# Second attention: VectorE computes some banks of exponentials, and the output tiles of two head groups are gathered into one

## What was changed

In steps 6, 7, 8 and 14 of every group of 18 of the second attention, one head of four is taken from ScalarE, whose instruction then covers 512 columns in place of 1,024. VectorE turns that bank of scores into the integer bits of a power of two (`take`), and later, for two banks at a time (1,024 columns), corrects the fraction by a polynomial in six operations (`power_op`). TensorE multiplies the two results of a set apart, at the end of pairs 8 and 9 of the group (`held_product`), and leaves that head out of the step's own products. TensorE waits for `taken` as well before it writes the bank again.

In both attentions the settled output of the two head groups goes without gaps into one tile (`gathered`), which is transposed once in place of twice, and `mix` makes one product for each tile in place of two, with weights in plain order.

```diff
+def gather(nc, ends, turned, recip, gathered, gp):
+    used = turned.rearrange("p (n r) -> p n r", r=32)[:, :, 0:2 * W9].rearrange("p n (s r) -> p n s r", r=W9)
+    ends.after(nc.vector.reciprocal(recip, used[:, :, :, D]))
+    blocks = turned.shape[1] // 32
+    ends.mark(nc.vector.tensor_tensor(gathered[:, :, gp, :, :], used[:, :, :, 0:D],
+                                      recip.rearrange("p n (s o) -> p n s o", o=1).broadcast_to([P, blocks, 2, D]), ALU.mult))
...
-            fill("mix", b - 1, 1, 3, 4)
+            fill("mix", b - 1, 1, 4)
...
+GROUP_STEPS = 18
+TAKES = {6: 2, 7: 3, 8: 0, 14: 1}
+POWER_SETS = ((0, 2), (2, 4))
+POWER_AT = ((5, 5, 5, 6, 6, 7), (8, 8, 8, 9, 9, 9))
+HELD_OUT = (8, 9)
...
+POWER_OPS = 6
...
+        held, bits = (t[:, :, :, :].bitcast(F32).rearrange("p z n t -> p (z n t)") for t in s["early"])
+        fraction = s["ext"][0]
...
-                        nc.scalar.activation(probs[t % RING][:, 2 * pair:2 * pair + 2, :],
-                                             scores[unit % SLOTS][:, :, :], ACT.Exp).then_inc(expd, 1)
+                        heads = [h for h in kept_heads(t) if h // 2 == pair]
+                        nc.scalar.activation(probs[t % RING][:, heads[0]:heads[-1] + 1, :],
+                                             scores[unit % SLOTS][:, heads[0] % 2:heads[-1] % 2 + 1, :], ACT.Exp).then_inc(expd, 1)
...
-                    nc.vector.transpose(on[e % ENDS][:, :], t[:, :]).then_inc(on_rdy, 1)
+                    gather(nc, ends, t[:, :], recip[:, :, :], s["gathered"][hf][:, :, :, :, :], gp)
+                    if gp == 1:
+                        ends.wait()
+                        nc.vector.transpose(on[hf][:, :], s["gathered"][hf][:, :, :, :, :].rearrange("p n g s d -> p (n g s d)")).then_inc(on_rdy, 1)
...
+                def take(t):
+                    h = TAKES.get(t % GROUP_STEPS)
+                    if h is None or t >= S:
+                        return
+                    unit = 2 * t + h // 2
+                    at = HALF * list(TAKES).index(t % GROUP_STEPS)
+                    dve.wait_ge(scored, unit + 1)
+                    nc.vector.tensor_scalar(bits[:, at:at + HALF].bitcast(U32), scores[unit % SLOTS][:, h % 2, :],
+                                            BITS_PER_E, BITS_OF_ONE, ALU.mult, ALU.add).then_inc(taken, 1)
+
+                def power_op(g, j, k):
+                    first, last = (HALF * n for n in POWER_SETS[j])
+                    y, out, m = bits[:, first:last], held[:, first:last], fraction[:, 0:last - first]
+                    if k == 0:
+                        dve.wait_ge(taken, len(TAKES) * g + POWER_SETS[j][1])
+                        if g > 0:
+                            dve.wait_ge(pv_done, GROUP_STEPS * g)
+                        ins = nc.vector.tensor_scalar(m.bitcast(U32), y.bitcast(U32), FRACTION, ONE, ALU.bitwise_and, ALU.bitwise_or)
+                    elif k == 1:
+                        ins = nc.vector.tensor_scalar(y.bitcast(U32), y.bitcast(U32), EXPONENT, None, ALU.bitwise_and)
+                    elif k < POWER_OPS - 1:
+                        power.wait()
+                        ins = nc.vector.scalar_tensor_tensor(out, m if k == 2 else out, QUARTIC[k - 2], m, ALU.add, ALU.mult)
+                    else:
+                        power.wait()
+                        ins = nc.vector.scalar_tensor_tensor(out, out, QUARTIC[k - 2], y, ALU.add, ALU.mult)
+                    power.mark(ins)
...
+                    take(2 * pair)
                     for n, kind, at, hf, piece, pieces in pieces_at(pair):
...
+                    take(2 * pair + 1)
+                    group, place = divmod(pair, GROUP_STEPS // 2)
+                    for j in range(2):
+                        for k in range(POWER_OPS):
+                            if POWER_AT[j][k] == place and group < 2 * B:
+                                power_op(group, j, k)
+                            elif POWER_AT[j][k] == place + GROUP_STEPS // 2 and group > 0:
+                                power_op(group - 1, j, k)
...
+                            pe.wait_ge(expd, unit + 1)
+                            h = TAKES.get(unit // 2 % GROUP_STEPS)
+                            if h is not None and h // 2 == unit % 2:
+                                pe.wait_ge(taken, taken_count(unit // 2))
...
-                        for h in range(G):
+                        for h in kept_heads(t):
...
+                def held_product(g, j):
+                    b, gp = divmod(g, 2)
+                    pe.wait_ge(powered, POWER_OPS * (2 * g + j + 1))
+                    for n in range(*POWER_SETS[j]):
+                        r = list(TAKES)[n]
+                        h, (gs, kt, _, _, _) = TAKES[r], plan[GROUP_STEPS * gp + r][2][0]
+                        nc.tensor.matmul(o_ps[32 * h:32 * h + 2 * W9, :],
+                                         vt[b % 2][:, kt, gp, h, W9 * gs:W9 * gs + 2 * W9], held[:, HALF * n:HALF * n + HALF],
+                                         start=False, stop=False, tile_position=(0, 32 * h))
...
-                        pe.wait_ge(on_rdy, ENDS * b + 2 + hf + 1)
-                        for t in (2 * piece, 2 * piece + 1):
-                            for gp in range(2):
-                                ins = by_columns(nc, side_tiles[:, t, :], on[2 * gp + hf][:, t * P:(t + 1) * P],
-                                                 s["wo_x1"][:, gp, :], start=gp == 0, stop=gp == 1)
+                        pe.wait_ge(on_rdy, 2 * b + hf + 1)
+                        for t in range(HT):
+                            ins = by_columns(nc, side_tiles[:, t, :], on[hf][:, t * P:(t + 1) * P], s["wo_x1"][:, :])
...
+                    for j in range(2):
+                        group, place = divmod(pair - HELD_OUT[j], GROUP_STEPS // 2)
+                        if place == 0 and 0 <= group < 2 * B:
+                            held_product(group, j)
```

More of the change, by code:

```diff
@@ L20 @@
 I32 = mybir.dt.int32
+U32 = mybir.dt.uint32
 ALU = mybir.AluOpType
@@ L177, in build @@
         for name in ("x_first", "x_second", "x_rest", "cn_zeroed", "cn_in", "zeroed", "made", "stored00", "stored01", "stored02",
-                     "stored03", "stored10", "stored11", "wo_in", "w1_in", "wo_zero", "ext_kept"):
+                     "stored03", "stored10", "stored11", "wo_in", "w1_in", "ext_kept"):
             s[name] = ctx.enter_context(nc.semaphore(name))
@@ L190, in build @@
                 "fc_t": sb0("fc_t", [P, FC, P]), "proj_t": sb0("proj_t", [P, FC, C]),
-                "wo_x": sb0("wo_x", [P, 2, C]), "wo_x1": sb0("wo_x1", [P, 2, C]),
+                "wo_x": sb0("wo_x", [P, C]), "wo_x1": sb0("wo_x1", [P, C]),
                 "head_of": sb0("head_of", [P, KN], BF16),
-                "on": [sb0(f"on{e}", [P, HALF]) for e in range(4)],
+                "on": [sb0(f"on{hf}", [P, HALF]) for hf in range(2)],
+                "gathered": [sb0(f"gathered{hf}", [P, HALF // 32, 2, 2, D]) for hf in range(2)],
                 "xs1": sb0("xs1", [P, BT, C]),
@@ L386, in _ @@
                     pool.wait_ge(headed, d + 2)
-                pool.memset(s["wo_x1"][:, :, :], 0.0)
-                pool.memset(s["wo_x"][:, :, :], 0.0).then_inc(s["wo_zero"], 1)
                 pool.memset(s["cn"]["w3"][:, :], 0.0).then_inc(s["cn_zeroed"], 1)
@@ L846, in side_fills @@
         if b < B:
-            fill("mix", b, 0, 26, 27)
+            fill("mix", b, 0, 27)
         if 0 < b < B:
@@ L936, in _ @@
                 load_pair(sp, s, 0, 0, 1, staged[1])
-                sp.wait_ge(s["wo_zero"], 1)
                 for name, slots, wait in (("L0_attn_w_out", s["wo_x"], s["wo_in"]), ("L1_attn_Wo", s["wo_x1"], s["w1_in"])):
[L939 to L943, removed]
+                    by_slot = a[name].rearrange("(u j d) c -> j u d c", u=4, j=G)
+                    for j in range(G):
+                        sp.dma_start(slots[32 * j:32 * j + 32, :], by_slot[j]).then_inc(wait, 16)
                 for n, name in enumerate(("L0_attn_b_out", "L1_attn_bo")):
@@ L1030, in end @@
                     t = turn[e % 2]
-                    used = t[:, :].rearrange("p (n r) -> p n r", r=32)[:, :, 0:2 * W9].rearrange("p n (s r) -> p n s r", r=W9)
+                    gp, hf = divmod(e % ENDS, 2)
                     dve.wait_ge(pv_done, STEP_END * e + STEP_END)
@@ L1036, in end @@
                     dve.wait_ge(o_free, e + 1)
-                    ends.after(nc.vector.reciprocal(recip[:, :, :], used[:, :, :, D]))
-                    ends.after(nc.vector.tensor_tensor(
-                        used, used, recip[:, :, :].rearrange("p n (s o) -> p n s o", o=1).broadcast_to([P, HALF // 32, 2, W9]), ALU.mult))
-                    nc.vector.transpose(on[e % ENDS][:, :], t[:, :]).then_inc(on_rdy, 1)
+                    gather(nc, ends, t[:, :], recip[:, :, :], s["gathered"][hf][:, :, :, :, :], gp)
+                    if gp == 1:
+                        ends.wait()
```

(65 more changed lines are left out.)

## What the kernel has to compute

```python
x = L0_attn_x                                  # (4, 1024, 128)
xn = layernorm(x)
x = x + (xn + attn0(layernorm(xn))) * silu(spiking_ffn(xn))      # full softmax attention
xn = layernorm(x)
# second attention: causal, with a slope for each head
scores = q @ k.T / sqrt(8) + alibi;  scores = where(causal, scores, min)
s = (softmax(scores) @ v).reshape(b, t, c) @ Wo + bo
x = x + s * silu(coupling_ffn(xn))
```

## Where the time went without the edit

| | us |
|---|---|
| median of 3 runs | 917.85 (917.49 to 920.62) |
| the profiled execution | 918.43 |
| its span | 916.5 |
| ScalarE (ACT) busy | 830.1 (91%) |
| TensorE (PE) busy | 796.1 (87%) |
| VectorE (DVE) busy | 406.5 (44%) |
| GpSimd (POOL) busy | 208.5 (23%) |

### One profiled run, no edit

One profiled execution on the slowest core, in us unless ns is written; L12 is line 12 of the kernel. 1 busy time (PEld: TensorE's weight loads), 2 busy tenths in 40 slices (PEclk: granted clock), 3 DMA queues, 4 the chain that ended last, 5 costly groups with the idle time before them and its releaser, 6 DMA issues. The chain is left out here.

```text
span 916.5 us, 23114 instructions
## 1 busy us (share of the span) xinstructions
PE 796.1 (87%) x9838; PEld 320.2 (35%) x9838; DVE 406.5 (44%) x878; ACT 830.1 (91%) x919; POOL 208.5 (23%) x261
## 2 busy tenths in 40 slices
PE   4849999899999999998999988856888888878977
PEld 2412434234343443433334433212333333333423
DVE  7821255443757446484545777880121121121122
ACT  7759999999999999999999956646999999999996
POOL 2201110130202212021211202002234334324333
PEclk9969999999999999999999999985999999999999
DMA  6882020200301202103000043010112022022000
GB/s 181 283 278 37 2 75 3 75 2 2 98 25 28 95 1 75 48 2 120 2 1 25 24 121 136 0 46 1 29 47 86 10 78 86 1 86 86 2 13 25
DMA packets 32048, 53.51 MB, mean 58 GB/s; under 512 B 5576, under 2 KB 16456, under 8 KB 31944
## 3 DMA queue, kind: packets, MB, share of 16 engines
q1 hardware_dynamic: 31944, 52.02, 18.0%
HBM read 31.29 MB, written 20.71 MB: 57 GB/s over the span
## 5 line engine op out<-in xcount | busy, mean ns | idle before, releaser
L973 ACT ACTIVATE a_probs<-a_sc 128x1024 f32<-128x1024 f32 x512 | 474.1, 1032 | 9.5 <-PE a_sc L1172 9.2
L1843 ACT ACTIVATE a_probs<-a_sc 128x1024 f32<-128x1024 f32 x288 | 270.0, 1041 | 23.8 <-PE a_sc L1995 17.2
L1187 PE MATMUL a_o<-a_probs,vt 128*18 128x256 f32 (+1 forms) x3072 | 271.6, 457 | 0.0
L2030 PE MATMUL a_o<-a_probs,vt 128*18 128x256 f32 (+3 forms) x1856 | 154.6, 442 | 0.9
L1172 PE MATMUL a_sc<-q_st,k_st 32*128 32x512 f32 x1024 | 131.0, 500 | 23.3 <-ACT a_probs L973 17.9
L1989 PE MATMUL a_sc<-q_st,k_st 32*128 32x512 f32 (+3 forms) x768 | 79.3, 428 | 56.8 <-ACT a_probs L1843 45.5
L1869 POOL TENSOR_SCALAR_AFFINE_SELECT a_probs<-a_probs 128x512 f32<-128x512 f32 x128 | 80.6, 648 | 194.7 <-ACT a_probs L1843 194.7
L1187 PEld LDWEIGHTS a_o<-a_probs,vt 128*18 128x18 f32 x3072 | 65.2, 97 | 143.2 <-issue 102.9
L1172 PEld LDWEIGHTS a_sc<-q_st,k_st 32*128 32x128 f32 x1024 | 50.4, 183 | 137.7 <-ACT a_probs L973 128.3
L1000 POOL TENSOR_TENSOR early<-early 128x512 f32<-128x512 f32 x32 | 38.3, 1198 | 179.2 <-DVE early L1110 179.2
L1902 DVE STREAM_TRANSPOSE a_turn<-a_o 128x512 f32<-128x512 f32 x15 | 10.8, 717 | 152.5 <-PE a_o L2030 152.5
(11 more groups left out here) (242 smaller groups left out, 754.9 us busy)
## 6 DMA issues: line engine op xcount, KB each, us to landing
q_st<-q_hl SPq DMA_DIRECT2D x48, 256.0 KB
k_st<-k_hl SPq DMA_DIRECT2D x48, 256.0 KB
q_hl<-parts SPq DMA_DIRECT2D x12, 512.0 KB, 4.3
k_hl<-parts SPq DMA_DIRECT2D x12, 512.0 KB, 4.7
q_hl<-early SPq DMA_DIRECT2D x4, 512.0 KB, 4.8
k_hl<-early SPq DMA_DIRECT2D x4, 512.0 KB, 5.2
out_dram<-x SPq DMA_DIRECT2D x7, 256.0 KB, 3.9
x<-in_L_attn_x_dram SPq DMA_DIRECT2D x3, 512.0 KB, 5.9
```

The source lines that it names most:

```text
L973: nc.scalar.activation(probs[t % RING][:, 2 * pair:2 * pair + 2, :], scores[unit % SLOTS][:, :, :], ACT.Exp).then_inc(expd, 1)
L1187: ins = nc.tensor.matmul(o_ps[32 * h:32 * h + 2 * W9, c0:c1], vt[b % 2][:, kt, gp, h, W9 * gs:W9 * gs + 2 * W9], probs[t % RING][:, h, c0: ...
L1843: nc.scalar.activation(probs[t % RING][:, 2 * pair:2 * pair + 2, :], scores[unit % SLOTS][:, :, :], ACT.Exp).then_inc(expd, 1)
L2030: ins = nc.tensor.matmul(o_ps[32 * h:32 * h + 2 * W9, q0:q0 + w], vt[b % 2][:, kt, gp, h, W9 * gs:W9 * gs + 2 * W9], probs[t % RING][:, h, ...
```

## Forecast, written ahead of the run

ScalarE's exponentials were taken to bound the second attention. Sum: 917.85 less 12.7 (shorter exponentials) plus 5.6 (TensorE falling behind) less 1 (`mix`) = 909.75, say 909.5 us; range 903.5 to 915.5.

## Measured

Run time went up by 1.2%.

| | before | changed |
|---|---|---|
| median of 4, us | 919.24 (917.49 to 921.28) | 930.52 (from 928.99) |
| ratio, 95% interval | | 1.012 (1.010 to 1.014) |
| the profiled execution, us (its span) | 918.43 (916.5) | 928.99 (927.3) |
| ScalarE idle before its exponentials of the second attention, us (of it behind TensorE) | 23.8 (22.5) | 41.8 (39.6) |
| last exponential's end to the end of the span, us | 8.6 | 12.0 |

The change made the kernel 1.2% slower, where 909.5 us was forecast. One of the four executions ran disturbed and is left out of the ratio; the other three have a median of 929.93 us. The first attention took the same time in both within half a microsecond.

A forecast was written before the change was run, and what follows sets the result against it.

The forecast's parts named there:

- It should not become the limit: Second attention: VectorE, busy about a fifth, takes on 18 us of a group's 32 or so, reading banks as early as ScalarE.
- The price of a short exponential: Second attention: 32 of 288 exponentials shrink from 1,024 to 512 columns, each saving about 0.40 us, 12.7 us in all.
- the first effect: Where exponentials of steps 6 and 7 shorten, TensorE will not keep up fully: 0.3 us a group.
- Held products: Where a held pair joins, TensorE falls behind: 0.2 us of delay for each, within 0.7 us a group, 5.6 us.
- The 0.53: TensorE's added work for each held pair, about 0.53 us, 16 times, 8.4 us; four heads were read as 0.53 us a group.
- the stretch had no room: TensorE's half pair with 16 products has little slack: 1.70 us follow 0.51 us of scores; next scores waited only 0.64 us.
- The gathering: First attention keeps its exponentials; only half of the `mix` multiplications goes there, off the path: at most 1 us.
- The strongest way to the other side: Each held pair, or a late power chain ahead, stalls ScalarE over 1 us: 16 us or more, near 922 us; slower 0.11.

## Afterwards

### Why the prediction was wrong

909.5 us was forecast and 930.5 measured, outside the range of 903.5 to 915.5 and on the other side of the 919.2 us before. Built up part by part, the kernel went from 919.9 to 916.4 us with the gathered tile alone, to 911.0 when 32 exponentials were shortened and nobody computed the rest, to 912.4 with VectorE's reads of the banks, to 923.9 with its polynomial, and to 930.5 with the held products (the separate products of the computed banks on TensorE). The main cause of the outcome: VectorE's polynomial (11.5 us) and the held products (6.7 us) cost 18 us on the path, while the shortened exponentials brought 5.3 and the gathered tile 3.5.

- **"It should not become the limit" (VectorE).** The forecast put VectorE's added work at nothing, and this is the step that failed. It was argued from VectorE's busy share, a fifth, and from the sum of its durations, which were nearly right (1.30 us an operation). What limits is order and deadline: VectorE works in order, a bank has to be read within about a microsecond for TensorE to write it again, and two operations, 2.8 us together, stood ahead of the read of step 14. TensorE waited 1.36 us there in four of the eight groups of the trace, and step 14 took 6.9 us more over eight groups than without the polynomial. With one operation put behind that read, the wait shrank to 0.31 us and the time stayed at 929.8 us: the held product then waited for the polynomial instead, up to 1.4 us at a time. At the end a chain of about ten microseconds of VectorE alone stood ahead of the last work; it added 2.25 us behind the last exponential with no held product, and no term of the sum stood for it.
- **The price of a short exponential, 0.40 us saved.** Right as a price (607 ns, and 0.42 us less), wrong as a gain. With nothing else added the 32 brought 5.3 us and not 12.7 (3.9 us in the steps concerned). The next step's scores need the bank of the step's first unit; when the first exponential is full and only the second is short, the second ends before the scores are there (ScalarE waited 0.25 us each time), and steps 6 and 7 saved 0.56 us of 6.8 over eight groups. Shortening the first unit instead made these two steps 6.1 us shorter and gave 2.6 back in step 8, where TensorE was full. The prediction had taken 0.3 us a group off for the first effect.
- **Held products, 0.2 us of delay each, 3.2 us in all.** Mis-sized: they cost 6.7 us, 8.9 in the steps that they delay. The stretch from one step's products to the next scores was 1.41 us without and 2.26 with one of them, 0.85 us and not 0.53, and ScalarE waited 1.11 us behind it. The 0.53 came of a wrong reading of the trace: it took four rows for the products of four heads, but each product leaves two rows, so that four heads are eight rows and a held set, two products, is four. Changed kernel, a held set and four heads:

```profile
700.01 1.03 PE L2110 MATMUL a_o<-early,vt 128*18 128x512 f32 x4
...
713.02 1.05 PE L2098 MATMUL a_o<-a_probs,vt 128*18 128x512 f32 x8 [0.15 <-DVE a_turn L1929]
```

  A held set takes as long as a whole step's products of 512 columns. That the stretch had no room was read rightly; the delay was put at less than half of the added work.
- **The gathering, at most 1 us.** It brought 3.5 us (interval 2.1 to 4.8), so the term was too small. In the trace 2.0 us lie in the first steps of the second attention, with a clock of TensorE that came back earlier; another kernel with the same tile had its clock back as late as before, so these are not shown to be the tile's. The 0.9 us less between the attentions is there in every trace with it; what makes them was not tried.
- **The strongest way to the other side** named stalls at the held products or a late chain of the polynomial ahead of them, at 922 us, and had a chance of 0.11. It was half right: ScalarE stalled at the held products, and the last chain came late, but the largest cost, the late read of a bank in step 14, was not in it. The time came out 8 us above it, and it was priced against a saving of 12.7 us of which 5.3 came.

What stays open: how much of the polynomial's 11.5 us is due to VectorE and GpSimd slowing each other (see the last section) rather than to the order of VectorE's work; no run took one of them away. An estimate from the trace of the changed kernel: the two operations ahead of the read of step 14 took 2.79 us where two such took 2.48 elsewhere, 0.3 us of the 1.36; in the last chain three operations took 1.64, 1.77 and 1.75 us against medians of 1.23, 0.69 and 0.68, 2.6 us more together, about as much as the end grew without held products. So the end may be mostly the mutual slowdown, and step 14 mostly the order.

### What to carry to other kernels

Work moved from a bound engine to an idle one carries deadlines with it: list, for every moved operation, who waits for its result and what stands ahead of it on the engine, which works in order; a busy share of a fifth says nothing about that. A shortened instruction gains only if the engine that feeds it can deliver sooner: find which buffer's release starts the next delivery, and shorten that one. Try the saving alone, with the computation left out; if it does not come then, the rest need not be written.

### What the runs showed of the hardware

The same operation of VectorE on 1,024 uint32 columns took 0.69 us in one group and 1.77 us in another. View of one line, changed kernel (count, duration ns min/median/max):

```profile
L1991 DVE TENSOR_SCALAR ext<-early x16: 651/686/1773, 641.7 to 910.2; 128x1024 uint32<-128x1024 uint32 x16
```

and the groups of GpSimd, 640 to 915 us:

```profile
L1896 POOL TENSOR_SCALAR_AFFINE_SELECT a_probs<-a_probs 128x512 f32<-128x512 f32 x120 | 96.4, 823 | 149.3 <-ACT a_probs L1870 149.3
L1884 POOL TENSOR_TENSOR a_mix<-a_mix,y 128x512 f32<-128x512 f32 x7 | 12.8, 1832 | 0.0
```

The long ones lie beside GpSimd's work:

```profile
689.63 2.25 POOL L1884 TENSOR_TENSOR a_mix<-a_mix,y 128x512 f32<-128x512 f32 x1
...
690.66 1.77 DVE L1991 TENSOR_SCALAR ext<-early 128x1024 uint32<-128x1024 uint32 x1
```

GpSimd's TENSOR_TENSOR took 2.25 us where the kernel before took 1.29; its masks took 823 ns in the mean against 649 before. The Trainium skill (SBUF — State Buffer, Who interferes with whom) has GpSimd use VectorE's second pair of ports, which a `tensor_scalar` in a two-port mode holds for the whole instruction, and whose read side an instruction of VectorE with two SBUF inputs uses too. The slowdowns on both engines agree with it. GpSimd's slower masks made TensorE wait for only 2.0 us in all in the changed kernel, so its loss did not come by that way.

TensorE's clock dipped for a few microseconds inside the second attention in some executions. In one, of the changed kernel without its held products, the granted clock was 0.50 from 718 to 720 us (1.2 GHz in place of 2.4; the columns are us, busy of PE, PEld, DVE, ACT, POOL, PEclk, DMA share, GB/s):

```profile
712.00:716.00 4.00, 4.00 (x53) 1.61 (x45) 3.34 (x6) 2.45 (x4) 0.64 (x1) 1.00 0.00 0
...
718.00:720.00 2.00, 2.00 (x17) 0.41 (x10) 0.00 (x0) 1.61 (x2) 1.11 (x3) 0.50 0.00 0
```

TensorE had been busy from 712 to 716 us and had waited once for 0.71 us before the clock fell. Sixteen products that take 1.48 us took 2.53, and the step 1.3 us more. Executions of the same kernel differ by that much, which is why the small steps above are read from the step times and not from single totals.
